# State ahead of the outputs formed as (keys^T rows) Wv, with Wk split first and Wo split in the last round

### What is the reference?

```python
def ffn(lhs, rhs):                       # rows and columns scaled to +-127, rounded
    ls, rs = absmax(lhs, 1) / 127, absmax(rhs, 0) / 127
    return (round(lhs / ls) @ round(rhs / rs)) * ls * rs

x = x + 0.5 * ffn(layernorm(x), rhs)
u = layernorm(x)
q, k, v = u @ Wq, u @ Wk, u @ Wv         # 16 heads, 32 / 32 / 64 wide
gk = log_sigmoid(u @ Wgk1 @ Wgk2 + bgk2) / 16
for t in rows:                           # per head
    h = h * exp(gk[t]) + outer(k[t], v[t])
    o[t] = (q[t] * 32 ** -0.5) @ h
o = o * rsqrt(mean(o * o) + eps) * gnw * silu(u @ Wg)
x = x + o @ Wo
x = x + 0.5 * ffn(layernorm(x), rhs)
```

### Which lines change?

In the rounds ahead no values are formed. For each round the keys (scaled by their decay, transposed to rows, split into two bf16 halves `KN`) are multiplied with the normed rows (`UN`, two halves, not transposed) and summed over the rounds in `PT` (1024 x 512, f32): `pe_p`, `act_p0`, `dve_p`. Once, inside the first main round, the sum is split and multiplied with Wv (`pe_state`); all 16 heads' blocks are computed, and `dve_h` takes the four on the diagonal of each group. Transposed rows for the gate and the keys now come by DMA in these rounds too (`u_turn`). ScalarE takes over subtracting the mean and the last step of the rounding of the first feed-forward step (`act_mid`, `act_t1`). GpSimd makes both halves of Wk, then Wq, Wv and Wg; Wo is loaded in the last main round into Wq's place, ScalarE scales it and makes its high half, GpSimd its low half, behind its copies of the state. The two DRAM buffers for Wo go.

```diff
+    WKS = [WQ[:, c * 2 * KD:(c + 1) * 2 * KD].bitcast(F32) for c in range(8)]
+    WQS = [(AM, GS)[c // 4][:, (c % 4) * KD:(c % 4 + 1) * KD] for c in range(8)]
+    WVS = [WG[:, c * 2 * D:(c + 1) * 2 * D].bitcast(F32) for c in range(8)]
...
+    UN = [[[OFS[:, 0:D], GT[:, :].bitcast(BF16)], [OFS[:, D:2 * D], HBD[:, :].bitcast(BF16)]],
+          [[VS[:, (2 * il + lo) * 512:(2 * il + lo + 1) * 512].bitcast(BF16) for lo in range(2)] for il in range(2)]]
+    KN = [[R0[:, (2 * il + lo) * 256:(2 * il + lo + 1) * 256].bitcast(BF16) for lo in range(2)] for il in range(2)]
+    PT = [(AM, GS)[dt // 4][:, (dt % 4) * 512:(dt % 4 + 1) * 512] for dt in range(8)]
+    PTB = [p.bitcast(BF16) for p in PT]
...
+    WOS = [x.bitcast(F32) for x in OT]
...
+    def pe_p(e, r):
+        for il in range(2):
+            e.wait_ge(*at("a_khn", r, il))
+            e.wait_ge(*at("v_kl", r, il))
         for dt in range(8):
-            ins = e.transpose(bank(4 + 2 * il + dt // 4)[:, (dt % 4) * 128:(dt % 4 + 1) * 128],
-                              src[:, dt * 128:(dt + 1) * 128], IDF[:, :])
-        done(ins, "t_u", n, il)
+            ps = unit(e, "p", r, dt)
+            for il in range(2):
+                u, k = UN[r % 2][il], KN[il]
+                for n, (ul, kl) in enumerate(((0, 0), (1, 0), (0, 1))):
+                    ins = e.matmul(ps, u[ul][:, dt * 128:(dt + 1) * 128], k[kl],
+                                   start=(il + n == 0), stop=(il == 1 and n == 2))
+            done(ins, "t_p", r, dt)
+    def pe_state(e):
+        e.wait_ge(*at("v_pl", 7))
+        e.wait_ge(*at("g_wv", 7))
+        for mc in range(4):
+            ps = bank(6 + mc // 2)[:, (mc % 2) * 256:(mc % 2 + 1) * 256]
+            n = 0
+            for plo, wlo in ((0, 0), (1, 0), (0, 1)):
+                for dt in range(8):
+                    c = wlo * 8 * D + dt * D + mc * 256
+                    ins = e.matmul(ps, PTB[dt][:, plo * 512 + mc * 128:plo * 512 + (mc + 1) * 128], WV[:, c:c + 256],
+                                   start=(n == 0), stop=(n == 23))
+                    n += 1
+        done(ins, "t_s", NP - 1, 1)
...
         if t == 0:
-            e.wait_ge(d_wo, 32 * 8)
+            e.wait_ge(*at("a_wo", 7))
+            e.wait_ge(*at("g_wo", 7))
...
         pe_busy(e, 24)
-        pe_u(e, 0, 0)
         for r in range(NP):
+            turns = ((0, lambda: pe_uq(e, r + 1, 0)), (1, lambda: pe_uq(e, r + 1, 1)))
+            pe_z(e, r)
+            pe_gk(e, r)
             if r == 0:
-                pe_v_first(e)
-                pe_z(e, r)
-                pe_v(e, r, 1, 0)
-                pe_gk(e, r)
-                pe_v(e, r, 1, 1, between=((12, lambda: pe_uq(e, r + 1, 0)),))
-                pe_uq(e, r + 1, 1)
-                pe_f1(e, r + 1, 0)
                 pe_qk(e, "k", WK, r, 0)
-                pe_f1(e, r + 1, 1)
+                pe_qk(e, "k", WK, r, 1, between=turns)
             else:
-                pe_v(e, r, 0, 0)
-                pe_z(e, r)
-                pe_v(e, r, 0, 1)
-                pe_gk(e, r)
-                pe_v(e, r, 1, 0, between=((16, lambda: pe_uq(e, r + 1, 0)),))
-                pe_uq(e, r + 1, 1)
-                pe_f1(e, r + 1, 0)
-                pe_v(e, r, 1, 1)
-                pe_f1(e, r + 1, 1)
-                pe_qk(e, "k", WK, r, 0)
-            pe_u(e, r + 1, 0)
-            pe_qk(e, "k", WK, r, 1)
-            pe_u(e, r + 1, 1)
+                pe_qk(e, "k", WK, r, 0, between=turns)
+            pe_f1(e, r + 1, 0)
+            pe_f1(e, r + 1, 1)
+            if r > 0:
+                pe_qk(e, "k", WK, r, 1)
             for il in range(2):
                 pe_tk(e, r, il)
-            for il in range(2):
-                pe_s(e, r, il)
+            pe_p(e, r)
         for r in range(NP, NR):
             more = r + 1 < NR
             pe_v(e, r, 0, 0)
             if r > NP:
                 pe_ms(e, r - 1, 1)
             pe_v(e, r, 0, 1, between=((8, lambda: pe_rb(e, r - 1, 1)),) if r > NP else ())
+            if r == NP:
+                pe_state(e)
             pe_z(e, r)
...
+    def dve_p(e, r, dt):
+        e.wait_ge(*at("t_p", r, dt))
+        last = r == NP - 1
+        e.wait_ge(*at("a_p0", dt))
+        if r > 1:
+            e.drain()
+        dst = EP[:, dt % 2 * 512:(dt % 2 + 1) * 512] if last else PT[dt]
+        done(e.tensor_tensor(dst, PT[dt], bank(unit_bank["p", r, dt]), ALU.add), "v_p", r, dt)
+    def dve_pl(e, dt):
+        e.wait_ge(*at("a_ph", dt))
+        done(e.tensor_tensor(PTB[dt][:, 512:1024], EP[:, dt % 2 * 512:(dt % 2 + 1) * 512], PTB[dt][:, 0:512],
+                             ALU.subtract), "v_pl", dt)
+    def dve_kl(e, r, il):
+        e.wait_ge(*at("a_khn", r, il))
+        if r > 0:
+            e.wait_ge(*at("t_p", r - 1, 7))
+        done(e.tensor_tensor(KN[il][1], bank(tk_bank(r, il)), KN[il][0], ALU.subtract), "v_kl", r, il)
...
         for r in range(NP):
-            dve_stats(e, r + 1)
-            dve_scales(e, r + 1)
-            dve_magic(e, r + 1, 0)
-            dve_magic(e, r + 1, 1)
             dve_min(e, r)
-            dve_f1(e, r + 1, 0)
             dve_scan(e, r)
-            dve_x2(e, r + 1, 0)
+            dve_apply(e, r + 1, 0)
+            dve_kt(e, r, 0)
+            dve_f1(e, r + 1, 1)
             dve_u(e, r + 1, 0)
-            if r == 0:
-                dve_kt(e, r, 0)
-            dve_apply(e, r + 1, 1)
+            dve_x2(e, r + 1, 1)
+            dve_kt(e, r, 1)
+            dve_ul(e, r + 1, 0)
             dve_u(e, r + 1, 1)
-            if r > 0:
-                dve_kt(e, r, 0)
-            dve_kt(e, r, 1)
             for il in range(2):
-                dve_ul(e, r + 1, il)
-        dve_h(e, NP - 1, 1)
+                dve_kl(e, r, il)
+            dve_ul(e, r + 1, 1)
+            if r == NP - 1:
+                dve_p(e, r, 0)
+                for dt in range(1, 8):
+                    dve_p(e, r, dt)
+                    dve_pl(e, dt - 1)
+                dve_pl(e, 7)
+                break
+            sums = iter(range(8 if r > 0 else 0))
+            def add(k):
+                for dt in itertools.islice(sums, k):
+                    dve_p(e, r, dt)
+            dve_mean(e, r + 2, 0)
+            add(2)
+            dve_mean(e, r + 2, 1)
+            add(2)
+            dve_largest(e, r + 2, 0)
+            add(1)
+            dve_largest(e, r + 2, 1)
+            add(1)
+            row_scales(e, r + 2)
+            add(1)
+            dve_scaled(e, r + 2, 0)
+            add(1)
+            dve_scaled(e, r + 2, 1)
...
+    def act_wo(e, c):
+        s = WOS[c % 4]
+        e.wait_ge(d_wo[c % 4], 16 * (c // 4 + 1))
+        done(e.activation(s, s, AF.Identity, scale=GNP[:, 0:1]), "a_wos", c)
+        e.wait_ge(*at("a_wos", c))
+        done(e.copy(WV[:, c * D:(c + 1) * D], s), "a_wo", c)
...
+            act_z(e, r)
+            act_log(e, r)
             if r == 0:
-                act_uh(e, 0, 1)
-                for c in range(6, 8):
-                    act_wkh(e, c)
-                act_v(e, r, 0, 0)
-                act_v(e, r, 0, 1)
-                act_z(e, r)
-                act_istd(e, r + 1)
-                act_v(e, r, 1, 0)
-                act_log(e, r)
-                act_uq(e, r + 1, 0)
-                act_v(e, r, 1, 1)
-            else:
-                act_v(e, r, 0, 0)
-                act_z(e, r)
-                act_istd(e, r + 1)
-                act_v(e, r, 0, 1)
-                act_log(e, r)
-                act_uq(e, r + 1, 0)
-                act_v(e, r, 1, 0)
+                act_t1(e, 1, 0)
+            act_uq(e, r + 1, 0)
+            act_t1(e, r + 1, 1)
             act_uq(e, r + 1, 1)
             act_decay(e, r)
-            if r > 0:
-                act_v(e, r, 1, 1)
             act_istd2(e, r + 1, 0)
+            act_uh(e, r + 1, 0)
             act_istd2(e, r + 1, 1)
-            act_uh(e, r + 1, 0)
-            for il in range(2):
-                act_khn(e, r, il)
+            act_khn(e, r, 0)
+            act_khn(e, r, 1)
             act_uh(e, r + 1, 1)
+            if r == NP - 1:
+                for dt in range(8):
+                    act_ph(e, dt)
+                break
+            copies = iter(range(8 if r == 0 else 0))
+            def copy(k):
+                for dt in itertools.islice(copies, k):
+                    act_p0(e, dt)
+            act_mid(e, r + 2, 0)
+            copy(2)
+            act_mid(e, r + 2, 1)
+            act_istd(e, r + 2)
+            copy(4)
+            act_t1(e, r + 2, 0)
+            copy(2)
...
+            else:
+                for c in range(4):
+                    act_wo(e, c)
             act_g(e, r, 0)
             act_khn(e, r, 0)
             act_sg(e, r, 0)
             if more:
                 act_khn(e, r, 1)
             act_sg(e, r, 1)
+            if not more:
+                act_wo(e, 4)
+                act_wo(e, 5)
             act_g(e, r, 2)
             act_sg(e, r, 2)
+            if not more:
```

(224 more changed lines are left out.)

176 lines of the change are left out of this document (80 added, 96 removed).

### Where does the old version spend its time?

One profiled execution on the slowest core, in us unless ns is written; L12 is line 12 of the kernel. 1 busy time (PEld: TensorE's weight loads), 2 busy tenths in 40 slices (PEclk: granted clock), 3 DMA queues, 4 the chain that ended last, 5 costly groups with the idle time before them and its releaser, 6 DMA issues.

```text
span 1128.7 us, 22160 instructions; the slowest of 8 cores (1122.1 to 1128.7 us)
## 1 busy us (share of the span) xinstructions
PE 1076.7 (95%) x8572; PEld 696.4 (62%) x8572; DVE 660.4 (59%) x1082; ACT 326.3 (29%) x576; POOL 187.6 (17%) x318
## 2 busy tenths in 40 slices
PE   4798989999999999999999999999999999999997
PEld 3345465678578568668667767757858744444443
DVE  6866766554645555555555465474442366666667
ACT  3841313123423423432432442441441410000000
POOL 0587888830000000000000000000000000000000
PEclk9999999999999999999999999999999999999999
DMA  8505334321211312212312212220126113444442
GB/s 264 173 26 164 95 121 135 122 74 58 57 57 57 58 38 76 58 38 76 57 39 76 50 46 76 35 61 38 17 80 232 53 63 113 137 142 137 132 113 93
DMA packets 89335, 99.80 MB, mean 88 GB/s; under 512 B 66192, under 2 KB 66192, under 8 KB 89232
## 3 DMA queue, kind: packets, MB, share of 16 engines
q1 hardware_dynamic: 67824, 78.46, 23.3%
q0 software_dynamic: 4224, 14.68, 4.1%
q10 hardware_dynamic: 17184, 5.25, 2.5%
HBM read 53.81 MB, written 29.36 MB: 74 GB/s over the span
## 4 chain that ended last, share of the span: by engine, by line
PE 86%; DVE 4%; DMA 3%; DVEq 2%; issue 2%; ACT 1%; POOLq 1%; POOL 0%; ACTq 0%; SPq 0%
PE PS L370 19%; PE PS L436 17%; PE PS L452 15%; PE PS L571 14%; PE PS L345 6%; PE PS L592 4%; DMA UTH<-BC 2%; PE PS L420 2%; PE PS L501 2%; PE PS L520 1%; POOLq L1361 1%; PE PS L541 1%; PE PS L552 1%; PE PS L465 1%; DMA WG<-wf 1%
## 5 line engine op out<-in xcount | busy, mean ns | idle before, releaser
L571 PE MATMUL PS<-WV,WQ 128*128 128x512 bf16 x768 | 168.2, 379 | 0.0
L370 PE MATMUL PS<-WV,UTH 128*128 128x512 bf16 x672 | 153.5, 379 | 6.8 <-DMA UTH<-BC 6.8
L571 PEld LDWEIGHTS PS<-WV,WQ 128*128 128x128 bf16 x768 | 74.9, 98 | 90.8 <-issue 0.7
L452 PE MATMUL PS<-UTH,WG 128*128 128x256 bf16 x1024 | 129.1, 273 | 0.0
L1438 POOL TENSOR_SCALAR HBD<-HS,PAR 128x256 f32<-128x256 f32 x32 | 18.3, 585 | 630.5 <-PE PS L528 512.6
L370 PEld LDWEIGHTS PS<-WV,UTH 128*128 128x128 bf16 x672 | 62.9, 98 | 85.5 <-issue 15.3
L452 PEld LDWEIGHTS PS<-UTH,WG 128*128 128x128 bf16 x1024 | 97.5, 98 | 18.7 <-issue 5.9
L436 PE MATMUL PS<-UTH,WK 128*128 128x256 bf16 x704 | 88.3, 274 | 4.4 <-DVE R L818 4.4
L370 PE MATMUL PS<-WV,UTL 128*128 128x512 bf16 x336 | 79.4, 379 | 0.0
L436 PEld LDWEIGHTS PS<-UTH,WK 128*128 128x128 bf16 x704 | 69.1, 98 | 16.7 <-issue 5.3
L345 PE MATMUL PS<-WF,UQT 128*128 128x512 bf16 x320 | 74.2, 385 | 4.4 <-DVE KT L893 3.9
(11 more groups left out here) (203 smaller groups left out, 1647.9 us busy)
## 6 DMA issues: line engine op xcount, KB each, us to landing
XS<-x SPq DMA_DIRECT2D x20, 512.0 KB, 4.0
x2s<-XS SPq DMA_DIRECT2D x16, 512.0 KB, 2.9
os<-OFS SPq DMA_DIRECT2D x16, 512.0 KB, 2.6
WQ<-os SPq DMA_DIRECT2D x16, 512.0 KB, 5.1
WK<-x2s SPq DMA_DIRECT2D x16, 512.0 KB, 3.4
y<-WK SPq DMA_DIRECT2D x15, 512.0 KB, 2.6
WG<-wf SPq DMA_DIRECT2D x8, 512.0 KB, 14.5
WQ<-wv SPq DMA_DIRECT2D x4, 512.0 KB, 18.2
```

Of the source, the lines that this page charges most:

```text
L370: ins = e.matmul(ps, x[:, dt * 256 + il * 128:dt * 256 + (il + 1) * 128], WV[:, c:c + 512], start=(n == 0), stop=(n == 23))
L452: ins = e.matmul(ps[:, m * 256:(m + 1) * 256], WG[:, c:c + 128], x[:, dt * 256:(dt + 1) * 256], start=(n == 0), stop=(n == 23))
L571: ins = e.matmul(ps, OT[t % 4][:, b:b + 128], WV[:, c:c + 512], start=(n == 0), stop=(n == 23))
```

### What were the times without the change?

| | |
|---|---|
| median of 3 executions | 1131.75 us (lowest 1131.07) |
| profiled execution: its time, its span | 1130.3 us, 1128.7 us |
| busy in the span: PE, DVE, ACT, POOL | 1076.7, 660.4, 326.3, 187.6 us |
| chain that ended last, by engine | PE 86%, DVE 4%, DMA 3% |
| moved by DMA | 99.80 MB, 88 GB/s |
| a load of 512 KB from issue to landing (`WK<-x2s`) | 3.4 us, median of 16 |

### What did the forecast say?

The prediction took TensorE to set the pace in the rounds ahead, and GpSimd's split of Wo to delay the output stage. Its sum was 1131.75 - 15 + 19, about 1136 us, range 1118 to 1151.

### Did it help?

Slower: a run takes 2.6% more time than it did.

The changed kernel takes 1161.57 us (median of 4 executions) against 1131.75 us of the kernel before (median of 3): ratio 1.0263, 95% interval 1.0232 to 1.0294. It is slower, by 30 us. The first two lines are the head of the page after, the others its busy tenths, granted clock and the total of the DMA queues.

A forecast was written before the change was run, and what follows sets the result against it.

The forecast's parts named there:

- this at 19 us: End of the main rounds: the splitting of Wo before the output stage was to lose 19 us.
- GpSimd's 27 us: Last main round: two state copies of 0.585 us and 32 subtractions of about 0.8 us before the output stage.
- some 10 us of TensorE's work: End of the main rounds: about 10 us left for TensorE, 5.3 us of gate product and two small products.
- ScalarE's hold of the squares: End of the main rounds: squares the last gate product waits for stand behind Wo's later chunks; no size of its own.
- the front ends some 15 us earlier: The three rounds ahead of the outputs, new state product included, were to end some 15 us earlier.
- rounds of 36 to 42 us: Rounds ahead: estimated length of each, with some 33 us of matmuls in it.
- 30 us less matmul work: Rounds ahead: 72 us of TensorE's work go and 42 us come, so TensorE has 30 us less to do.
- a line through the other engines: Rounds ahead: log, scan, residual, normalization, keys, their split and transposing DMAs keep a round at 36 to 42 us.
- the chain from 67.0 to 209.1 us: Rounds ahead: 142 us of waits, nearly all matmul, from first value product to first main round, with TensorE setting the pace.
- The forecast's own way to slower: No gain in front; loads, ScalarE and GpSimd in sequence lose 35 us at the end: 1165 us; chance of slower 0.09.

The follow-up runs named there:

- both edits: Changed kernel with GpSimd's subtractions for Wo ahead of its last state copy and TensorE's idle stretches in the rounds ahead filled by unread matmuls: 1137.56 us, ratio 1.0064.

### Why was the prediction wrong?

**The main cause of the loss is the splitting of Wo in the last main round.** Put alone into the kernel before, it took 1150.95 us against 1129.67: 21 of the 30 us. In the trace TensorE stands 19.9 us in the last product with Wg, waiting for ScalarE's squares. They stand behind Wo's chunks 4 to 7, whose loads wait for GpSimd to free the buffers, and GpSimd, in program order, waits for the last round's first output product before its first subtraction. With the subtractions moved ahead of that wait the kernel took 1144.12 us, a ratio of 1.0127 in place of 1.0263: 15 us come from the place alone.

**The forecast had put this at 19 us, and that the number came near is in part luck.** It reckoned GpSimd's 27 us, from 32 subtractions of 0.8 us, less some 10 us of TensorE's work, which makes 17 and not 19. Here 24 of the subtractions took 15.08 us, 0.63 us each, and GpSimd was done by 922.2 us, 25.9 us after that first output product. TensorE began the first product with Wo 7.7 us later, at 929.9. In the kernel before it had needed 11.9 us from the output product's end (884.9 us) to there. First the kernel before (core 7), then the changed one (core 1):

```profile
896.76 5.35 PE L571 MATMUL PS<-WV,WQ 128*128 128x512 bf16 x24
```

```profile
929.92 5.35 PE L591 MATMUL PS<-WV,WQ 128*128 128x512 bf16 x24
```

So GpSimd's end alone would have cost some 14 us (an estimate, 25.9 - 11.9). ScalarE's hold of the squares, which the forecast named only beside it, was the longer way.

**The step that failed is that the front ends some 15 us earlier, in rounds of 36 to 42 us.** It ends 9 us later instead: the changed kernel's ratio is 1.0263, that of its end alone 1.0187 (some 9 us, give or take 4), and in the traces the product of the decay gate in the first main round starts 9.5 us later on the mean of the eight cores. From that product to the next the first two rounds took 49.0 and 43.7 us there, against 47.0 and 48.3 in the kernel before. From the third round's to that of the first main round it took 66.3 us against 52.6, and 10.5 of these are the new state product.

The forecast took 30 us less matmul work (reckoned at the full clock) for time, and by an estimate left only half of it to a line through the other engines. The work did go, but the waits grew. In the old rounds TensorE waits about 13 us (core 7):

```profile
PE PS L436 <- DVE R L818: 4.4, 2, 3.1
...
PE PS L345 <- DVE KT L893: 3.9, 1, 3.9
```

The first is vector work ahead of the keys, the second ahead of the feed-forward step; the others are smaller. In the new rounds it waits 12.1 us before the first normed rows, 11.2 for scaled keys, 7.2 for their low halves, 4.2 for the transposing DMAs and 3.6 for a copy, 38 us. In TensorE's order no other matmul stands there, since the value products that filled these gaps are the work that was taken away.

**Two of its rows were misread.** It called the chain from 67.0 to 209.1 us nearly all matmul, from the first value product on. But the value products begin at 56.3 us:

```profile
56.29 3.61 PE L390 MATMUL PS<-WV,UTH 128*128 128x512 bf16 x16 [1.35 <-ACT UTH L1118]
```

72 of the 288 matmuls that went, some 16 us of work, stood ahead of the decay gate's first product, and without them that product came only 1.6 us earlier (71.4 against 73.0 us, mean of the eight cores). And only 114.6 of the 142 us are matmul. In two rounds the chain leaves TensorE for VectorE's residual and normalization, for 10.6 us and, here, for 12.2 (132.95 to 145.15); the matmuls that went aren't in these stretches:

```profile
129.29 3.47 PE PS L345 x16
...
132.95 0.65 DVEq L866
...
145.15 6.79 PE PS L436 x48
```

**The forecast left out the clock.** In these waits the granted clock fell, to a mean of 0.87 from 71 to 203 us, where the old rounds had 0.98 (67 to 209 us), and matmuls behind the longer waits ran at 1.2 GHz: 12 of 512 columns in 5.29 us, 24 of them in the same time at 2.4 GHz. With 88 idle matmuls put into the gaps the clock was 0.99 and the kernel took 1152.39 us, a ratio of 1.0201: 7 us back, with more work for TensorE. So of the 24 us between the forecast of the front and what it took, 7 are the clock's. The Trainium skill, in "TensorE: Matmul & The Clock Gate", Part 1, lists two states of TensorE's clock gate, 1.2 GHz when idle and 2.4 GHz when busy; the trace agrees, with these 5.29 us for 12 and for 24 matmuls.

**What makes a round long is only partly shown.** The number of TensorE's matmuls doesn't, since 88 more of them made the kernel faster. Moving the input loads to another queue gave 1163.83 us, no gain. Cutting 5 us of VectorE's additions from one round shortened that round by 2 to 3 us and the time by 2 us, within the uncertainty. The chain goes from the decay gate's product through ScalarE's log, VectorE's residual and normalization, the keys and their split, with no single step that carries it. That this line sets the length fits the waits, but no run shortened it as a whole, so the cause of the remaining 17 us stays open.

**The two losses are separate.** With both edits together the kernel took 1137.56 us, ratio 1.0064, which is what the two savings add up to. The forecast's own way to slower, no gain in front and 35 us lost at the end (1131.75 + 35 is 1167 us, not its 1165), came near the measured time by other parts: 9 us in front and 21 at the end.

### What carries over to other kernels?

Work on an idle engine is free only if nothing in that engine's program order stands ahead of it: look at what the instruction before it waits for, and at who waits for the buffers that it frees. Where matmuls are taken out of a stage with a long line through other engines, count what they were covering; here the time went into waits, and the clock that fell in them made the matmuls behind them slower. Read the chain for the pieces that aren't matmul before you count a matmul saved as time saved. A few idle matmuls in such gaps are worth a run.

### What was not expected of the hardware?

- 88 matmuls whose result nobody reads, placed in the gaps of the first 203 us, made the whole kernel 7 us faster.
- Two transposing DMAs took SyncE 4.95 and 4.80 us to issue while loads of Wv were still on their way (issued up to 50.3 us, the slowest 13.0 us to landing); the next pair took 1.22 and 2.91 us.

```profile
53.89 4.95 SPq L1549 DMA_TRANSPOSE UTH<-OFS  x1
58.94 4.80 SPq L1551 DMA_TRANSPOSE UTL<-GT  x1
...
64.48 1.22 SPq L1549 DMA_TRANSPOSE UTH<-OFS  x1
65.80 2.91 SPq L1551 DMA_TRANSPOSE UTL<-HBD  x1
```
